# The rotation of queries and keys in the last attention: bias on ScalarE, products on GpSimd

**Profiler page.** One profiled execution on the slowest core, in us unless ns is written; L12 is line 12 of the kernel. 1 busy time (PEld: TensorE's weight loads), 2 busy tenths in 40 slices (PEclk: granted clock), 3 DMA queues, 4 the chain that ended last, 5 costly groups with the idle time before them and its releaser, 6 DMA issues.

```text
span 3641.7 us, 47794 instructions
## 1 busy us (share of the span) xinstructions
PE 3153.4 (87%) x16748; PEld 1882.4 (52%) x16748; DVE 2584.3 (71%) x5551; ACT 1947.4 (53%) x4975; POOL 1154.6 (32%) x749
## 2 busy tenths in 40 slices
PE   5995899999888699999989589999378999998998
PEld 4982667777733277767764256666123333333332
DVE  8226888888477888888748666664477878887883
ACT  3112666666622366666653266665036666666666
POOL 0004656566300566556520011111112323222322
PEclk9567999999999799999999899999579999999999
DMA  5401001000100000011010111110243434343430
GB/s 131 117 33 38 21 21 31 21 21 21 31 6 19 9 22 21 21 27 26 21 27 1 37 42 36 35 30 15 51 68 60 76 57 79 63 75 55 83 54 22
DMA packets 142733, 148.06 MB, mean 41 GB/s; under 512 B 23515, under 2 KB 130181, under 8 KB 137989
## 3 DMA queue, kind: packets, MB, share of 16 engines
q1 hardware_dynamic: 136094, 141.70, 19.1%
q10 hardware_dynamic: 6400, 3.31, 0.4%
HBM read 85.47 MB, written 30.15 MB: 32 GB/s over the span
## 4 chain that ended last, share of the span: by engine, by line
PE 61%; DVE 15%; DMA 10%; ACT 7%; issue 3%; POOL 2%; SPq 1%; POOLq 0%; ACTq 0%; DVEq 0%
DMA h_ks<-qk_scratch 6%; PE ps L459 6%; PE ps L104 5%; PE ps L485 5%; PE ps L516 4%; PE ps L1478 4%; PE ps L1453 3%; PE ps L1468 3%; PE ps L495 3%; PE ps L263 3%; PE ps L470 3%; ACT l_pm L538 2%; DMA qk_scratch<-h_part 2%; PE ps L762 2%; PE ps L768 2%
## 5 line engine op out<-in xcount | busy, mean ns | idle before, releaser
L1658 DVE TENSOR_REDUCE h_mx<-ps 128x1 f32<-128x512 f32 x1024 | 647.5, 681 | 148.7 <-PE ps L1453 147.8
L1583 ACT ACTIVATE h_pt<-ps 128x512 f32<-128x512 f32 x1024 | 550.7, 601 | 287.3 <-PE ps L1468 282.7
L538 ACT ACTIVATE l_pm<-ps,l_nmx 128x128 f32<-128x128 f32 x1024 | 366.8, 384 | 264.0 <-DVE l_nmx L624 264.0
L1453 PE MATMUL ps<-h_ks,h_qs 96*128 96x512 bf16 x1024 | 405.8, 398 | 97.9 <-DMA h_ks<-qk_scratch 84.4
L1468 PE MATMUL ps<-h_qs,h_ks 96*128 96x512 bf16 x1024 | 394.0, 390 | 12.0 <-DMA h_qs<-mx_scratch 5.7
L445 POOL TENSOR_TENSOR l_t<-l_t 128x1024 f32<-128x1024 f32 x128 | 301.7, 2357 | 235.6 <-DVE l_t L615 235.6
L430 POOL TENSOR_TENSOR l_pm<-l_pm,l_rc 128x1024 f32<-128x1024 f32 x128 | 242.9, 1898 | 374.0 <-DVE l_rc L646 374.0
L459 PE MATMUL ps<-l_wq,R 128*128 128x512 f32 x512 | 290.1, 696 | 64.1 <-DVE l_t L615 45.3
L485 PEld LDWEIGHTS ps<-l_kt,l_qd 128*128 128x128 f32 x2048 | 270.9, 193 | 11.2 <-issue 1.3
L1478 PE MATMUL ps<-h_pt,h_va 128*32 128x512 f32 x2048 | 274.4, 609 | 0.0
L485 PE MATMUL ps<-l_kt,l_qd 128*128 128x128 f32 x2048 | 271.6, 276 | 0.0
(11 more groups left out here) (215 smaller groups left out, 6269.7 us busy)
## 6 DMA issues: line engine op xcount, KB each, us to landing
h_qs<-qk_scratch SPq DMA_DIRECT2D x144, 128.0 KB
h_ks<-qk_scratch SPq DMA_DIRECT2D x144, 128.0 KB
c_w<-in_taps SPq DMA_DIRECT2D x32, 512.0 KB, 5.3
l_vs<-l_vt SPq DMA_DIRECT2D x32, 512.0 KB, 5.7
l_vs<-l_vt SPq DMA_DIRECT2D x32, 384.0 KB, 3.7
qk_scratch<-h_part SPq DMA_DIRECT2D x32, 384.0 KB, 4.1
a_xin<-in_x SPq DMA_DIRECT2D x16, 256.0 KB, 6.2
s_scratch<-m_s SPq DMA_DIRECT2D x16, 256.0 KB, 2.0
```

What stands on the lines that cost most here:

```text
L538: ins = a.e.activation(self.PM[:, k, w8, :], ps[:, 4 + half, 128 * (w8 % 4):128 * (w8 % 4) + 128], ACT.Exp, bias=self.nmx[:, k, w8:w8 + 1] ...
L1453: pe.e.matmul(ps[:, at % 3, :], QS[0:KR, k, h, 128 * qt:128 * qt + 128], KS[0:KR, k, h, :], start=True, stop=True).then_inc(self.seen, 1)
L1583: a.e.activation(self.PT[:, key % 2, j, n, :], ps[:, 3 + at % 3, :], ACT.Exp, scale=1.0 / math.sqrt(8.0)).then_inc(self.exp, 1)
L1658: v.e.tensor_reduce(mx[:, b % 2, u:u + 1], ps[:, at % 3, :], AX, ALU.max, negate=True).then_inc(self.maxed, 1)
```

**Starting point.**

| what | value |
|---|---|
| time, median of 3 runs | 3652.98 us (3651.84 to 3659.91) |
| profiled execution: its own time, its span | 3643.72 us, 3641.7 us |
| mean granted clock of PE | 0.919 |
| busy over the span: PE, DVE, ACT, POOL | 87%, 71%, 53%, 32% |
| busy in 3000 to 3200 us (last attention): PE, DVE, ACT, POOL | 188.73, 166.03, 133.41, 62.79 us |
| first and last start of DVE's bias and product (h_rot) | 2577.1 and 3497.8 us |
| PE idle ahead of the maxima's matmuls, ended by h_ks's read from qk_scratch | 84.4 us, 13 times, longest 36.8 us |

**Task.**

```python
def apply_rope(x, rope):
    x1, x2 = (x[..., ::2], x[..., 1::2])
    cos = rope[..., ::2]
    sin = rope[..., 1::2]
    return jnp.concatenate([x1 * cos - x2 * sin, x1 * sin + x2 * cos], axis=-1)

def proj(W, bias):
    y = x @ W.T + bias
    return y.reshape(B, N, H, hd).transpose(0, 2, 1, 3)

q = apply_rope(proj(Wq, bq), rope)
k = apply_rope(proj(Wk, bk), rope)
v = apply_rope(proj(Wv, bv), rope)
scores = jnp.einsum('bhqd,bhkd->bhqk', q, k) / math.sqrt(hd)
probs = jax.nn.softmax(scores, axis=-1)
out = jnp.einsum('bhqk,bhkd->bhqd', probs, v)
```

**Modification.** ScalarE reads bank 6 and adds the bias (`Identity` with a bias column), and GpSimd multiplies by RC in place, twice, before it adds. DVE does none of it. In ScalarE's program the two steps for n=0 and n=1 stand at slots 3 and 6 for s=0, and at 23 and 29 for s=1; the casts of the first and second part move from slots 8 and 11 to 10 and 13, and from 31 and 34 to 34 and 37. PE's program stays as it was.

```diff
@@ gpsimd @@
         def heads(b, s):
             if b < NB:
-                g.wait_ge(self.rotated, 4 * b + 2 * s + 2)
+                for n in range(2):
+                    g.wait_ge(self.rotated, 4 * b + 2 * s + n + 1)
+                    g.step(g.e.tensor_tensor(rot[:, n, :], rot[:, n, :], self.RC[:, n, :], ALU.mult))
+                g.settle()
                 g.e.tensor_tensor(rot[:, 0, :], rot[:, 0, :], rot[:, 1, :], ALU.add).then_inc(self.added, 1)
...
+        g.wait_ge(self.w, 784)
@@ scalar @@
+        def heads(b, s, n):
+            if b < NB:
+                a.wait_ge(self.hm, 4 * b + 2 * s + n + 1)
+                a.wait_ge(self.rested, 2 * b + s)
+                a.e.activation(self.rot[:, n, :], ps[:, 6, :], ACT.Identity,
+                               bias=self.cb[:, 2 * s + n:2 * s + n + 1]).then_inc(self.rotated, 1)
...
-        for s in range(2):
-            first_part(0, s)
-            other_parts(0, s)
-        for s in range(2):
-            first_part(1, s)
-            other_parts(1, s)
+        a.wait_ge(self.w, 784)
+        for b in range(2):
+            for s in range(2):
+                heads(b, s, 0)
+                heads(b, s, 1)
+                first_part(b, s)
+                other_parts(b, s)
...
-                if slot == 8:
+                if slot == 3:
+                    heads(b + 2, 0, 0)
+                if slot == 6:
+                    heads(b + 2, 0, 1)
+                if slot == 23:
+                    heads(b + 2, 1, 0)
+                if slot == 29:
+                    heads(b + 2, 1, 1)
+                if slot == 10:
                     first_part(b + 2, 0)
-                if slot == 11:
+                if slot == 13:
                     other_parts(b + 2, 0)
...
-                if slot == 31:
+                if slot == 34:
                     first_part(b + 2, 1)
-                if slot == 34:
+                if slot == 37:
                     other_parts(b + 2, 1)
@@ vector @@
-        def heads(b, s, n):
-            if b < NB:
-                v.wait_ge(self.hm, 4 * b + 2 * s + n + 1)
-                v.wait_ge(self.rested, 2 * b + s)
-                v.e.scalar_tensor_tensor(self.rot[:, n, :], ps[:, 6, :], self.cb[:, 2 * s + n:2 * s + n + 1],
-                                         self.RC[:, n, :], ALU.add, ALU.mult).then_inc(self.rotated, 1)
...
         blank(0)
-        for s in range(2):
-            heads(0, s, 0)
-            heads(0, s, 1)
         values(0)
...
-                if slot == 2:
-                    heads(b + 2, 0, 0)
-                if slot == 5:
-                    heads(b + 2, 0, 1)
-                if slot == 22:
-                    heads(b + 2, 1, 0)
-                if slot == 28:
-                    heads(b + 2, 1, 1)
```

More of the change, by code:

```diff
@@ L1708, in vector @@
         for u in range(64):
[L1709 to L1716, removed]
             if u == 36:
```

**After the run.** Run time went up by 0.88%.

The kernel became slower: 3680.18 us (median of 6 runs, 3668.1 to 3690.25) against 3652.41 us (median of 6, 3628.6 to 3659.91), a ratio of 1.0088 with a 95% interval of 1.0052 to 1.0125. The difference of the medians is 27.8 us; the ratio is taken over all runs and not from the two medians.

A forecast was written before the change was run, and what follows sets the result against it. The prediction took a loop through the keys to bound the last attention, not DVE. Longer loop 33 us, less 7 for DVE's relief and 7 at the start, gave 19 us more: 3672 us, between 3645 and 3690.

The forecast's parts named there:

- What sets the end: Last attention: a loop through the keys, 61.75 us per iteration, sets the end; DVE, 166 of 200 us busy, does not.
- The keys' tail: Last attention's loop: GpSimd product and later casts add 2.6 us in 11 batches, 1.5 us in three, about 33 us.
- DVE's relief: Last attention: taking 48 us of work from DVE returns perhaps 0.5 us per iteration, 7 us in all.
- The start: Start of the last attention: ScalarE need not wait for the clearing of h_qs; 7 us come back.
- The route by which it was to end faster: Slots 0 to 28 paced by DVE: 3.0 us per iteration back, loop 1.1 us longer, about 3620 us; faster: chance 0.16.

**Why the prediction was right in its direction and short in its size.**

Forecast were 3672 us, 19 us more; measured were 3680.18 us, 27.8 us more, and the sum came near it by luck, with two terms that were wrong and partly cancelled. A slot, below, is one of the 64 steps into which a batch is cut, each with one matmul of scores for the maxima and one for the weights; an iteration is one batch.

- **What sets the end.** A loop through the keys (products for the keys, parts, store to DRAM, read, the next iteration's maxima) was said to bound the last attention, and DVE not. That holds: DVE lost its 48 us of work here, and the kernel got slower.
- **The keys' tail.** It was to grow by 2.6 us per iteration and to be paid in full in 11 of 14 iterations and with 1.5 us in the others, 33 us. It did grow by 2.7 us in the mean (from 5.2 to 7.9 us between the last read and the last part). The step that failed is that this lies on the path at full length: before, the keys' store waited some 3 us behind loads issued ahead of it on the same queue (it took 6.0 us in the mean over the 11 on the chain, after the change 3.1 over 14), and what the tail took more came back there. With the keys alone changed the kernel was 0.24% slower, not 0.9%.
- **DVE's relief.** It was to give back 0.5 us per iteration, 7 us. Its sign was wrong: the first 28 slots became 3.7 us longer, from 28.9 to 32.6 us. Handing the read of PSUM bank 6 to ScalarE was taken as a swap of 0.75 us for 0.62 us (0.68 measured), and where it stands in ScalarE's program was counted for the casts but not for the reads.
- **The start.** 7 us were to come back there, since ScalarE need not wait for the clearing of the tiles. From the landing of the last table to the first maximum of the second batch it took 119.9 us before and 114.4 after: 5.4 us.

**The main cause of the loss** is the place of the queries' and keys' reads in ScalarE's program. At slots 3, 6, 23 and 29 each read stands behind the exponential of the slot in which PE made the products, so bank 6 comes free later, and PE, whose next step in bank 6 is the transpose at slot 3, waits: 12.4 us in total ahead of it, 2.1 us before the change. In 8 of 13 iterations of the last attention PE does so while its clock is still at 1.2 GHz, to which it had fallen around the wait for the keys, and there the clock came back to 2.4 GHz 8.3 to 9.7 us after the iteration's first matmul for the maxima; before the change it came back after 3.9 to 6.2 us where it had fallen. Slots 0 to 5 took 9.56 us in the mean, not 7.05. With only the queries changed the kernel was already 0.79% slower (0.53 to 1.05%), with the keys' tail as it was; and with the full change, but ScalarE's four reads one place earlier, ahead of that exponential, the loss went from 0.88% to 0.32% (0.12 to 0.51%), and the 12.4 us to 0.3 us. The 0.32% that were left, with a keys' tail of 8.8 us, were not split further.

The route by which it was to end faster (slots 0 to 28 paced by DVE) did not show: with DVE free of all four operations those slots took 32.6 us, and 29.8 with the early reads, against 28.9 before.

**What to carry to other kernels.**

When work that frees a shared PSUM bank moves to another engine, the place of the read in that engine's program order can count more than its duration: put it ahead of whatever in the same slot waits for a later matmul. Before a delay on a loop is priced, look at what the next transfer on it waits for: a store that queues behind loads can absorb microseconds of delay, while a delay ahead of the loads is paid in full. And an engine with spare time on average, as DVE here, need not give anything back when it is relieved.

**What the runs showed of the hardware.**

- A short wait of PE went with a later return of its clock: 0.84 us of idle time of PE, shortly after it had begun again at a granted clock of 0.50, went with 1.1 us more on top of it until the second products' start in that iteration (7.49 us from one pair of products to the next, in place of 5.52; 0.84 of the difference of 1.97 are the later transpose). Where PE kept the full clock, slots 0 to 5 took 6.0 us before and 7.3 us after; where it did not, 7.2 to 8.3 us before. After, the 8 iterations in which the clock was still at 0.50 throughout this idle time took 10.3 to 11.0 us, and 2 in which it was back about as the idle time began took 8.8. With ScalarE's reads one place earlier, and this idle time at 0.3 us or less, PE kept the full clock in no iteration, and none took more than 8.2 us.
- The same 384 KB store took 2.5 us on an idle queue and 6.4 us when it was issued 6 us behind three transfers of 256 KB.
- DVE took a median of 0.751 us for the bias and the product together out of PSUM, and 0.751 us for the bias alone, in the kernel in which GpSimd multiplied.
